# Turning the last graph layer: aggregation by features first, linear layer behind it, two biases folded into a feature

### Which function is being tuned?

```python
def _L1_gnn_ref(node_feats, adj_matrix, W_lin, b_lin, W_q, W_k):
    X = leaky_relu(node_feats @ W_lin + b_lin)
    q = leaky_relu(node_feats @ W_q)
    k = leaky_relu(node_feats @ W_k)
    ...
def _L3_gnn_ref(H, A, mask, W, b):
    A_hat = A + jnp.eye(N, dtype=A.dtype)
    deg = A_hat.sum(axis=-1)
    dis = (deg + EPS) ** (-0.5)
    A_norm = dis[:, :, None] * A_hat * dis[:, None, :]
    H_lin = jnp.einsum('bni,oi->bno', H, W) + b
    out = jnp.einsum('bnm,bmo->bno', A_norm, H_lin)
    out = out * mask[:, :, None]
    return jax.nn.relu(out)
x = _layernorm(x + _L0_gnn_ref(...), axis=-1)   # convolution of 17 taps, messages, gates
x = _layernorm(x + _L1_gnn_ref(...), axis=-1)   # sigmoid attention
x = _layernorm(x + _L2_gnn_ref(x, adj), axis=-1)  # aggregation in a tangent space
x = _layernorm(x + _L3_gnn_ref(x, adj, nodemask, W, b), axis=-1)
```

### What does the change do?

The adjacency of the last layer gets the unit matrix added on its own blocks (in the loop after the third layer has read it). VectorE scales the third norm's tiles by the degree factor straight from Z2, as FS; their last feature is replaced by that factor. TensorE multiplies FS by the adjacency into sums by features (four products 512 wide), ScalarE copies them to G3, and the linear layer follows. As a normed row sums to zero, the last feature isn't needed: the last row of the weights is subtracted from all others, and its place takes the bias; the tiles hold ones there (X1T) or the degree factor (FS). The matmul that lays down the bias row stays for the messages alone. The transposes of the third norm, the scaling behind the linear layer and the sum with the own row go. Engine orders change as shown.

```diff
+            V.memset(X1T[96:P, :], 1.0)
...
-                A(X1T[:, :], query_bank(n)[:, :], ACT.Copy).then_inc(ev["x1t_ready"], 1)
+                A(X1T[0:P - 1, :], query_bank(n)[0:P - 1, :], ACT.Copy).then_inc(ev["x1t_ready"], 1)
...
-            def third_norm_by_features(n):
-                act.wait_ge(ev["x3t_done"], n["r"])
-                A(X3T[:, :], third_norm_bank(n)[:, :], ACT.Copy).then_inc(ev["x3t_ready"], 1)
+            def last_sums(n):
+                act.wait_ge(ev["agg3_done"], n["r"])
+                A(G3[:, :], last_sums_bank(n)[:, :], ACT.Copy).then_inc(ev["gt_ready"], 1)
...
-                    sigmoids(n, 0, 1)
+                    sigmoids(n, 0, 2)
                 if rear:
                     support_tanh(n)
                 if mid:
-                    sigmoids(n, 1, C)
+                    sigmoids(n, 2, C)
...
+            V.tensor_tensor(WF[:, P:5 * P], WF[:, P:5 * P], W[:, W_SPLIT:W_SPLIT + 4 * P], ALU.subtract).then_inc(
+                s_rows, 1)
...
-            def scaled_linear(n):
-                dve.wait_ge(ev["hlin_done"], n["r"])
-                V.tensor_tensor(HS[:, :, :], chunked(hlin_bank(n)), spread(DIS[:, :]), ALU.mult).then_inc(
-                    ev["hs_ready"], 1)
+            def own_loops(n):
+                dve.wait_ge(ev["agg2_done"], every(n["r"]))
+                V.tensor_tensor(own_entries(n), own_entries(n), IDENT[:, :].unsqueeze(1).to_broadcast([P, C, P]),
+                                ALU.add).then_inc(ev["own_added"], 1)
+
+            def scaled_norm(n):
+                dve.wait_ge(ev["ln2_rstd"], n["r"])
+                dve.wait_ge(ev["dis_ready"], n["r"])
+                V.tensor_tensor(D[:, 3, :], RSTD[:, ROW[2], :], DIS[:, :], ALU.mult).then_inc(ev["scale_ready"], 1)
+                dve.wait_ge(ev["scale_ready"], n["r"])
+                dve.wait_ge(ev["agg3_done"], n["r_prev"])
+                V.tensor_copy(FS[:, :, P - 1], DIS[:, :])
+                for c in range(C):
+                    V.tensor_scalar(FS[:, c, 0:P - 1], Z2[:, c, 0:P - 1], NMEAN[:, 2, c:c + 1], D[:, 3, c:c + 1],
+                                    ALU.add, ALU.mult).then_inc(ev["fs_ready"], 1)
...
-            def last_sum(n):
-                dve.wait_ge(ev["agg3_done"], every(n["r"]))
-                V.tensor_tensor(RES[:, :, :], chunked(K1), HS[:, :, :], ALU.add).then_inc(ev["res_ready"], 1)
...
-                V.tensor_tensor(RES[:, :, :], RES[:, :, :], spread(DM[:, :]), ALU.mult).then_inc(
+                V.tensor_tensor(RES[:, :, :], chunked(K1), spread(DM[:, :]), ALU.mult).then_inc(
                     ev["res_scaled"], 1)
...  the slot on VectorE
                 if rear:
                     degree_guard(n)
+                    own_loops(n)
                     ball_factor(n)
                     second_residual(n)
                 if mid:
                     attention01(n)
                 if rear:
+                    scaled_norm(n)
+                if mid:
+                    attention23(n)
+                if rear:
                     third_norm(n)
-                if mid:
-                    attention23(n)
-                if rear:
                     degree_mask(n)
-                    scaled_linear(n)
...  TensorE
-            def rows_of(out, row, tile, wgt):
-
-                mm(out[:, :], PICK[0:64, :], RB[:, row, :], start=True, stop=False, skip_group_check=True)
+            def rows_of(out, tile, wgt):
+
                 for c in range(C):
-                    last = mm(cols(out, c), cols(tile, c), wgt, start=False, stop=(c == C - 1),
-                              skip_group_check=True)
+                    last = mm(cols(out, c), cols(tile, c), wgt, start=True, stop=True)
...
+            def last_aggregation(n):
+                pe.wait_ge(ev["own_added"], n["r"])
+                pe.wait_ge(ev["fs_ready"], every(n["r"]))
+                for k in range(C):
+                    last = mm(last_sums_bank(n)[:, :], FS[:, k, :], adjacency(n)[:, k, :], start=(k == 0),
+                              stop=(k == C - 1))
+                last.then_inc(ev["agg3_done"], 1)
+
+            def last_linear(n):
+                pe.wait_ge(ev["gt_ready"], n["r"])
                 if n["last"]:
                     pe.wait_ge(ev["end_scaled"], C)
-                aggregate_nodes(lambda c: last_bank(n, c), adjacency(n), HS, ev["agg3_done"], chunks)
+                for c in range(C):
+                    mm(cols(last_bank(n, c), c), cols(G3, c), plain(F_OUT), start=True, stop=True).then_inc(
+                        ev["hlin_done"], 1)
...  the slot on TensorE
-                if rear:
-                    third_norm_by_features(n)
                 taps(14, 16)
                 if rear:
-                    last_linear(n)
+                    last_aggregation(n)
                 if mid:
                     attention_degree(n)
                 taps(16, TAPS).then_inc(ev["conv2_done"], 1)
                 reset_gate_of_x(n)
-                if rear:
-                    last_aggregation(n)
                 gates_of_messages(n)
+                if rear:
+                    last_linear(n)
                 if mid:
                     attended(n)
```

More of the change, by code:

```diff
@@ L51 @@
     "ssu_ready nu_pow nu_ready tanh_ready rnu_ready g2_ready z2_ready "
-    "x3_ready x3t_done x3t_ready hlin_done hs_ready agg3_done dm_ready res_ready res_scaled z3_ready out_ready "
-    "hm_ready end_scaled end_z3"
+    "x3_ready own_added scale_ready fs_ready agg3_done gt_ready hlin_done dm_ready res_scaled z3_ready out_ready "
+    "end_scaled end_z3"
 ).split()
@@ L56, with adj_resnorm_kernel @@
 DMA_EVENTS = "x_loaded adjf_loaded adjm_loaded adjr_loaded adjn_loaded mask_loaded out_stored".split()
-def adj_resnorm_kernel(nc, xT_d, adjT_d, adj_d, mask_d, weights_d, rows_d, params_d, sqmat_d, ident_d, pick_d, out_d):
+def adj_resnorm_kernel(nc, xT_d, adjT_d, adj_d, mask_d, weights_d, less_d, rows_d, params_d, sqmat_d, ident_d, pick_d, out_d):
     ctx = ExitStack()
@@ L74, in adj_resnorm_kernel @@
         WL = sb("WL", [P, W_SPLIT], F32R)
-        ROWS = sb("ROWS", [P, 3, N])
-        RB = sb("RB", [2 * P // 4, 3, N], F32R)
+        ROWS = sb("ROWS", [P // 2, N])
+        RB = sb("RB", [P // 2, N], F32R)
         PICK_F = sb("PICK_F", [P, P])
@@ L93, in adj_resnorm_kernel @@
         X_IN = sb("X_IN", [P, N])
-        ADJF = sb("ADJF", [P, C, N])
-        ADJM = sb("ADJM", [P, C, N])
-        ADJR = sb("ADJR", [P, C, N])
+        ADJF_ALL, ADJM_ALL, ADJR_ALL = (sb(n, [P, C * (N + P)]) for n in ("ADJF", "ADJM", "ADJR"))
+        ADJF, ADJM, ADJR = (a[:, 0:C * N].rearrange("p (c n) -> p c n", c=C) for a in (ADJF_ALL, ADJM_ALL, ADJR_ALL))
         ADJN = sb("ADJN", [P, C, N])
@@ L135, in adj_resnorm_kernel @@
         Z2, X3 = sb("Z2", [P, C, P]), sb("X3", [P, C, P])
-        X3T, HS = sb("X3T", [P, N]), sb("HS", [P, C, P])
-        RES, Z3, HM = sb("RES", [P, C, P]), sb("Z3", [P, C, P]), sb("HM", [P, C, P])
+        FS, G3 = sb("FS", [P, C, P]), sb("G3", [P, N])
+        RES, Z3 = sb("RES", [P, C, P]), sb("Z3", [P, C, P])
         DM = sb("DM", [P, C])
@@ L197, in cols @@
             return t[:, c * P:(c + 1) * P]
-        def hlin_bank(n):
-            return F1 if n["drain"] else K2
         def first_norm_of(n):
@@ L209, in third_norm_of, with last_sums_bank @@
             return X1 if n["last"] else X3
-        def third_norm_bank(n):
+        def last_sums_bank(n):
             return K2 if n["last"] else K1
@@ L228, in adjacency, with own_entries @@
             return ADJF if n["last"] else ADJM if n["drain"] else ADJR
+        def own_entries(n):
+            a = ADJF_ALL if n["last"] else ADJM_ALL if n["drain"] else ADJR_ALL
+            return a[:, :].rearrange("p (c m) -> p c m", c=C)[:, :, 0:P]
         def query_bank(n):
@@ L243, in _ @@
             sp.dma_start(PICK_F[:, :], pick_d).then_inc(s_plain_w, 16)
-            sp.dma_start(ROWS[:, :, :], rows_d).then_inc(s_plain_w, 16)
+            sp.dma_start(ROWS[:, :], rows_d).then_inc(s_plain_w, 16)
             sp.dma_start(WF[:, :], weights_d[:, W_SPLIT:]).then_inc(s_plain_w, 16)
+            sp.dma_start(W[:, W_SPLIT:W_SPLIT + 4 * P], less_d).then_inc(s_plain_w, 16)
             sp.dma_start(ADJF[:, :, :], adjT_d[0].rearrange("(c p) n -> p c n", p=P)).then_inc(ev["adjf_loaded"], 16)
@@ L282, in loads @@
                 if not static or 0 <= t - 1 < B - 2:
-                    sp.wait_ge(ev["agg3_done"], every(n["r"]))
+                    sp.wait_ge(ev["agg3_done"], n["r"])
                     sp.dma_start(ADJR[:, :, :], adjT_d[last].rearrange("(c p) n -> p c n", p=P)).then_inc(
@@ L548, in body @@
                 if mid:
-                    sigmoids(n, 1, C)
+                    sigmoids(n, 2, C)
                 if not isinstance(t, int) or t >= 3:
                     output(16 * (n["r_prev"] - 1), n["r_prev"])
+                summed_messages(n)
                 if rear:
-                    third_norm_by_features(n)
```

(108 more changed lines are left out.)

### Where does the old version spend its time?

The page is one execution under the profiler, slowest core; times in us unless marked ns, Lnnn a source line. Parts: engine busy times, 40 slices in busy tenths (PEclk is TensorE's granted clock), DMA queues, the critical chain, the costliest instruction groups (busy, mean ns, idle before and its releaser), DMA issues.

```text
span 842.5 us, 12623 instructions
## 1 busy us (share of the span) xinstructions
PE 792.6 (94%) x4048; PEld 585.6 (70%) x4048; DVE 559.8 (66%) x1850; ACT 434.5 (52%) x941; POOL 140.7 (17%) x166
## 2 busy tenths in 40 slices
PE   5999999999999999999999999999999999998854
PEld 3657777676877767687776768777676877766654
DVE  7255677676667767666775766678576676856665
ACT  5263728356373835628374562837457283743441
POOL 0000212211121211112121211112121111212221
PEclk9999999999999999999999999999999999999876
DMA  6332321413332141423214133321413322111000
GB/s 213 112 113 100 113 89 51 138 51 125 100 112 90 40 157 50 124 100 112 77 50 155 54 118 106 112 71 54 151 61 112 112 101 76 48 51 63 1 13 25
DMA packets 46584, 75.84 MB, mean 90 GB/s; under 512 B 4064, under 2 KB 12768, under 8 KB 46432
## 3 DMA queue, kind: packets, MB, share of 16 engines
q1 hardware_dynamic: 46560, 75.55, 26.3%
HBM read 71.35 MB, written 4.19 MB: 90 GB/s over the span
## 4 chain that ended last, share of the span: by engine, by line
PE 77%; DVE 15%; issue 3%; ACT 3%; POOL 1%; DMA 0%; SPq 0%; DVEq 0%; POOLq 0%; ACTq 0%
PE CONV L1202 19%; PE K L1171 18%; PE F L1289 6%; PE C L1282 6%; PE F L1211 5%; PE K L1163 4%; PE C L1211 3%; PE F L1163 2%; PE C L1216 2%; DVE Z L938 2%; PE F L1271 2%; PE K L1269 2%; PE K L1161 2%; PE K L1156 1%; DVE ST L943 1%
## 5 line engine op out<-in xcount | busy, mean ns | idle before, releaser
L1202 PE MATMUL CONV<-H1H,WH 128*128 128x512 f32 x272 | 119.5, 439 | 7.4 <-DVE H1L L693 7.3
L1202 PE MATMUL CONV<-H1H,WL 128*128 128x512 f32 x272 | 107.3, 394 | 0.0
L1202 PE MATMUL CONV<-H1L,WH 128*128 128x512 f32 x272 | 107.2, 394 | 0.0
L314 POOL TENSOR_TENSOR RSTD<-VEPS,POW 128x4 f32<-128x4 f32 x48 | 49.6, 1033 | 294.1 <-DVE VEPS L675 294.1
L1202 PEld LDWEIGHTS CONV<-H1H,WH 128*128 128x128 f32 x272 | 51.4, 189 | 26.2 <-issue 16.3
L511 ACT ACTIVATE R<-F,BG 128x512 f32<-128x512 f32 x16 | 11.0, 688 | 102.9 <-PE F L1211 102.9
L437 ACT ACTIVATE BIG<-C 128x512 f32<-128x512 f32 x64 | 37.9, 594 | 45.7 <-PE C L1282 45.7
L1202 PEld LDWEIGHTS CONV<-H1L,WH 128*128 128x128 f32 x272 | 51.4, 189 | 12.0 <-issue 3.8
L1202 PEld LDWEIGHTS CONV<-H1H,WL 128*128 128x128 f32 x272 | 51.2, 188 | 11.8
L1282 PE MATMUL C<-QT,KT 128*128 128x512 f32 x128 | 59.4, 605 | 0.0
L1171 PEld LDWEIGHTS K<-XS,BIG 128*128 128x128 f32 x496 | 57.8, 192 | 1.3
(11 more groups left out here) (242 smaller groups left out, 1806.0 us busy)
## 6 DMA issues: line engine op xcount, KB each, us to landing
ADJF<-in_adjT SPq DMA_DIRECT2D x16, 1024.0 KB, 5.2
ADJN<-in_adj SPq DMA_DIRECT2D x16, 1024.0 KB, 6.9
ADJM<-in_adjT SPq DMA_DIRECT2D x15, 1024.0 KB, 5.2
ADJR<-in_adjT SPq DMA_DIRECT2D x14, 1024.0 KB, 5.2
X_IN<-in_xT SPq DMA_DIRECT2D x16, 256.0 KB, 2.6
out<-OUT SPq DMA_DIRECT2D x16, 256.0 KB, 2.3
BIG<-in_weights SPq DMA_DIRECT2D x1, 1088.0 KB, 5.3
ROWS<-in_rows SPq DMA_DIRECT2D x1, 768.0 KB, 6.5
```

The costliest lines, as they stand in the source:

```text
L314: nc.gpsimd.tensor_tensor(RSTD[:, row, :], VEPS[:, row, :], POW[:, 0, :], ALU.pow).then_inc(ev[f"ln{layer}_rstd"], 1)
L1202: last = mm(CONV[:, :], w[:, W_CONV2 + k * P:W_CONV2 + (k + 1) * P], h[:, k:k + N], start=(k == 0 and i == 0), stop=(k == TAPS - 1 and i = ...
```

### How fast was the old version?

| what | value |
|---|---|
| median of 3 runs | 843.41 us (840.2 to 845.59) |
| the profiled execution | 844.44 us, span 842.5 us |
| mean granted TensorE clock | 0.978 |
| TensorE matmul busy | 792.6 us, 94% of the span |
| VectorE busy | 559.8 us, 66% |
| ScalarE busy | 434.5 us, 52% |
| GpSimd busy | 140.7 us, 17% |
| chain that ended last | PE 77%, DVE 15%, issue 3%, ACT 3%, POOL 1% |

### Faster or slower?

Run time went down by 2.4%.

The changed kernel takes 822.92 us (median of 4 runs, 821.9 to 823.69) against 842.75 us of the kernel before (median of 4, the three runs of before and one more): a ratio of 0.9763, 95% interval 0.9729 to 0.9797, that is 17 to 23 us.

What follows compares the result with a forecast made beforehand. TensorE's matmul chain was taken to bound the steady loop, with ScalarE and VectorE only at a slot's end. From 843.4 us, 20 us for the slots and 2 for the last graph leave 821 us, 8 in 10 between 814 and 830.

Steps and rivals of the forecast that it cites:

- TensorE's matmuls set the slot: Steady loop: waits run almost gaplessly along TensorE's matmuls, so one taken out shortens every slot by what it held.
- First wrong term: Loop slot: transposes 0.44 us, two bias matmuls 0.43 each, aggregation about 0.1; 1.4 us a slot, 20 us over fourteen or so.
- the linear products stay at 1.09 us: Last linear layer in each slot: its four products on TensorE stay, at 1.09 us.
- Second wrong term: Last graph: net gain of 2 us, with the pairwise start of the residual given up.
- the prediction's list of what leaves its path: Last graph: transposes (1.24 us), bias (about 0.7) and scaling (0.69) leave the path.
- a wait at the attended product: Attention degree loses nearly all slack before that product; a 3 us wait in 14 slots gives about 863 us; slower: chance 0.03.
- the own loops fit into VectorE's waiting: VectorE in the loop: the added operation for them fits into its 2.10 us of waiting ahead of the ball factor.

### Why was the prediction right: two errors that cancelled?

The time, 822.9 us for a forecast of 821, came by the predicted mechanism. But two terms of the sum were wrong, one in each direction, so that the closeness is luck; and a condition was missed on which more than half of the gain hangs.

**What held: TensorE's matmuls set the slot.** The prediction took a slot of the loop for a chain of TensorE's matmuls, so that what is taken out counts in full. The slot went from 49.33 to 47.46 us. The parts by the chain of waits: 0.86 us for two bias matmuls, 0.40 for the linear products behind them (twice 1.09 to 0.89), 0.44 for the transposes, 0.14 for the aggregation (3.57 to 3.43), together 1.84 of 1.87 us.

**The main cause is the fold of the two biases, with the second sigmoid ahead of the tanh.** With the old layer, the biases folded and that order the kernel took 824.95 us, ratio 0.9779 and 48.09 us a slot. With the turned layer and that order, but bias matmuls laid back as zeros, it took 840.19 us, ratio 0.9954 and 48.72 us a slot. So of a slot's 1.87 us the fold gives 1.26 and the turn of the layer about 0.6. That the fold with this order comes so near to the whole change's 0.9763 doesn't mean that the turn gives nothing in the loop: by the traces it brings 9.4 us up to the last slot and costs 5.5 us behind it, in the ending.

**First wrong term: the slot's gain, 1.4 us forecast, 1.87 measured.** The step that failed was to let the linear products stay at 1.09 us because their instructions stay. They cost 0.89 us once the bias matmul in front is gone. The reason is that matmul's 64 rows: the weight loads before and behind it aren't hidden (0.37 and 0.25 us without a load in front of them). When a matmul of zeros was laid in front of the products of the changed kernel again, it held 0.23 us of the chain with 128 rows and the products behind it 0.89; with 64 rows 0.43 and 1.09. The bias of the messages, which the change leaves, still shows 0.42 and 1.09. So the fourteen or so slots gave 25.1 us, not 20. Two thirds of the fold's gain is the price of the narrow shape: each bias held 0.63 us, 0.40 of it by its rows.

The Trainium skill, page "TensorE: Matmul & The Clock Gate", section "The mechanism" of Part 3, says that weight loads overlap with running matmuls only where the row groups differ. The trace doesn't agree: the load for a 128-row matmul behind another of 128 rows is hidden (it starts 0.23 us after the load before), and the load that changes from 64 rows to 128 is not. The same section also names a background weight buffer by which a load is pulled ahead; the hidden loads would fit that, but no row here shows which way they took.

**Second wrong term: the ending, 2 us of gain forecast, about 1.5 us of loss measured.** The last graph alone did become shorter, by 2.08 us from its third norm on, as the prediction's list of what leaves its path had it. The step that failed was to leave out what the new order does ahead of it. The last slot, with what follows up to the next graph's transposes, grew by 1.66 us, above all since the third graph from the end is aggregated inside it and no longer in waits behind it. The last graph's third norm came 1.90 us later, since its support product, ready at 786.8 us, stood until 790.4 behind another graph's 6.0 us aggregation. With both put into another order and the loop untouched the kernel took 817.25 us; the first stretch was 2.64 us shorter, and the rest up to the end 2.0 us.

**The missed condition: the sigmoids.** The prediction named a wait at the attended product as the way to lose; there was none, its operand XS being written by 452.2 us and read from 453.4. The real one lay earlier, and one line of the diff, which the prediction didn't speak of, took it away. The second sigmoid stood behind a tanh that waits for GpSimd's powers. In the kernel before TensorE came late enough for it not to matter: no wait stands in front of its attention products. The fold alone, without moving the sigmoid, took 833.16 us where 825 was expected, with 0.35 us of waiting in each slot and the attention's eight records spread out by 0.6 us. The changed kernel with only that line put back took 835.32 us: 0.72 us of waiting and 0.99 us a slot. So the line carries some 11 to 13 us of the change (13 slots of 0.99 us; by the two ratios 1.35%), and without it the change would have brought about 1%.

**Also said too lightly: that the own loops fit into VectorE's waiting.** They do by their length, but GpSimd's power of the degrees beside them takes 1.38 us in place of 1.01, so that the tanh comes 0.37 us later. In the loop the moved sigmoid hides it; in the last slot, which keeps the old order, TensorE waits 0.67 us. The sixteen powers average 1.36 us in every kernel here with the addition, and 1.03 in every one without it. The Trainium skill, page "SBUF — State Buffer", section "SBUF: two separate sides", says that a VectorE operation with two inputs from SBUF and a GpSimd operation that reads SBUF exclude each other; the 0.37 us agrees with that, but no run here takes the addition alone out to show it.

The traces differ by 23.6 us and the medians by 19.8; the interval of the ratio reaches to 22.8 us, and the profiled executions are single ones. What the rest is stays open.

### What carries over to other kernels?

Price a small matmul by what the chain gains when it is gone, its neighbours included: a 64-row matmul held 0.43 us and made the products behind it 0.20 us dearer, where one with 128 rows held 0.23 us and nothing more. When the busiest engine gets faster, list for each of its buffers who empties it and what stands in front of that in the other engine's program; here one tanh between two sigmoids would have kept more than half of the gain. Sum the ending by itself, product by product, since an order that fits the loop can put a ready product behind one that waits.

### What did the runs show of the hardware that was not expected?

The same four-product aggregation, 512 columns wide, took 6.0 us in the changed kernel's ending and 3.60 us in the ending with another order. The granted clock was 0.61 and 1.00 in these stretches (1.00 is the 2.4 GHz level, 0.50 the 1.2 GHz one). In the first TensorE had been idle for 7.93 us before it; in the second it had come straight from other products, of which the first sixteen records ran at 0.50 for 3.6 us after 10.15 us of idling. In both kernels what came first behind the wait paid the lower clock (the aggregation's first 3.4 us in the changed kernel ran at 0.50 too). The other order didn't save that cost: the aggregation and the support's products, back to back, took 9.6 us in the first and 10.2 us in the second. It put the support's products, on which the last graph waits, ahead.
